# Gate product moved to VectorE, skip to ScalarE, a shorter norm chain and an earlier decayed product in a Mamba-2 mixer

### What is the reference?

```python
x = x + mixer(layernorm(x))     # this part
x = x + ffn_fp4(layernorm(x))   # FP4 weights, RMS norm at the end

# mixer
zxbcdt = u @ W_in.T
z, xBC, dt = ...                              # 1024, 1024 + 64 + 64, 16
dt = softplus(dt + dt_bias)
xBC = silu(conv_b + causal_conv4(xBC))        # four taps
x, B, C = ...                                 # 16 heads of 64
Acum = cumsum(dt * A)                         # in chunks of 64 tokens
y = scan_in_chunks(x * dt, exp(Acum), B, C)   # within chunk, and state from chunk to chunk
y = (y + x * D) * silu(z)                     # skip, gate
y = y * rsqrt(mean(y * y) + eps) * norm_w
return y @ W_out.T
```

### Which lines change?

The gate product goes from GpSimd to VectorE, behind the next chunk's mixing product. The skip product goes from GpSimd to ScalarE, as eight scaled copies for each pair of chunks. The third chunk's decayed product goes from behind the second chunk's conv taps to directly behind the dt chain. Both Newton chains lose one of four rounds. The broadcast of the inverse root goes to another bank (`pS`) and waits for less; one projection tile goes ahead of the wait for the mean square. The normalisation of y, its high and low halves and the waits of the output projection are split in two by columns, and the second tile's normalisation goes behind the first tile's low half and `x_dt`; the last two gate activations go behind the second tile's high half.

```diff
-NLINK = 13
+NLINK = 10
...
-        def rsqrt_rows(s, proj):
-
-            if proj:
-                pe.wait_ge(s_gc, 1 + (s + 2) * 3)
-            pe.wait_ge(s_ms, 1 + s + 1)
+        def rsqrt_rows(s):
+
+            pe.wait_ge(s_state, 1 + (s + 1) * 2 * NC)
             pe.wait_ge(s_diag, 1 + s * NT + NT)
-            last = nc.tensor.matmul(pM[:, 0:T], ones[:], diag[:].rearrange("p t n -> p (t n)"), start=True, stop=True)
+            last = nc.tensor.matmul(pS[:, 0:T], ones[:], diag[:].rearrange("p t n -> p (t n)"), start=True, stop=True)
...
             square_sums(s, proj)
             if proj:
+                tile(s + 1, IN_TAIL[2])
                 wait_dt_b_g(s + 1)
-                tile(s + 1, IN_TAIL[2])
+                x_pair(s + 1, 1 - par, 0, 0)
                 dt_b_g(s + 1, 1 - par)
-                x_pair(s + 1, 1 - par, 0, 0)
-            rsqrt_rows(s, proj)
+            rsqrt_rows(s)
...
+        def skip(s, par, pair):
+            ps = slice(pair * P, (pair + 1) * P)
+            act.wait_ge(s_xp, 1 + s * NC + 2 * pair + 2)
+            for j in range(JT):
+                last = act.activation(xT[par][:, j, ps], xT[par][:, j, ps], ACT.Copy, scale=d_skip[:, j:j + 1])
+            last.then_inc(s_xd, 1)
+
+        def y_hi(s, par, t):
+            for half in range(2):
+                js = slice(half * JT // 2, (half + 1) * JT // 2)
+                act.wait_ge(s_yn, 1 + 2 * s * NT + 2 * t + half + 1)
+                act.activation(y_h[t][:, js, :], xT[par][:, js, t * P:(t + 1) * P], ACT.Copy).then_inc(s_yh, 1)
...
+            y_hi(s, par, 0)
+            if proj:
                 gate_in(s + 1, other, IN_TAIL[3] - NCONV)
-            for t in range(NT):
-                act.wait_ge(s_yn, 1 + s * NT + t + 1)
-                act.activation(y_h[t], xT[par][:, :, t * P:(t + 1) * P], ACT.Copy).then_inc(s_yh, 1)
-                if proj:
-                    gate_in(s + 1, other, JT - 2 + t)
+            y_hi(s, par, 1)
+            if proj:
+                gate_in(s + 1, other, IN_TAIL[4] - NCONV)
+                gate_in(s + 1, other, IN_TAIL[5] - NCONV)
             if proj:
                 decays(s + 1, 0)
+                skip(s + 1, other, 0)
                 decays(s + 1, 1)
...
             if proj:
+                skip(s + 1, other, 1)
                 decays(s + 1, 3)
...
     def gpsimd(pool, head):
-        def skip(s, par, c):
-            cs = slice(c * CHUNK, (c + 1) * CHUNK)
-            pool.wait_ge(s_xp, 1 + s * NC + 2 * (c // 2) + 2)
-            pool.tensor_tensor(xT[par][:, :, cs], xT[par][:, :, cs], d_skip[:, :, None].to_broadcast([P, JT, CHUNK]),
-                               ALU.mult).then_inc(s_xd, 1)
-            pool.wait_ge(s_xd, 1 + s * NC + c + 1)
-
-        def gated(s, par, c):
-            cs = slice(c * CHUNK, (c + 1) * CHUNK)
-            pool.wait_ge(s_ya, 1 + s * NC + c + 1)
-            pool.wait_ge(s_free, 1 + (s + 1) * NPROJ)
-            pool.tensor_tensor(xT[par][:, :, cs], xT[par][:, :, cs], gate[par][:, :, cs], ALU.mult).then_inc(s_y, 1)
-            pool.wait_ge(s_y, 1 + s * NC + c + 1)
...
             for c in range(NC):
-                if c == 0:
-                    skip(s, par, 0)
-                gated(s, par, c)
-                if c + 1 < NC:
-                    skip(s, par, c + 1)
-                if c > 0:
-                    sum_squares(s, c - 1)
-            sum_squares(s, NC - 1)
+                sum_squares(s, c)
...
-            for i in range(4):
+            for i in range(3):
                 link(dve.tensor_tensor(a, rs[:], rs[:], ALU.mult))
...
+        def gated(s, par, c):
+            cs = slice(c * CHUNK, (c + 1) * CHUNK)
+            dve.wait_ge(s_ya, 1 + s * NC + c + 1)
+            dve.wait_ge(s_free, 1 + (s + 1) * NPROJ)
+            dve.tensor_tensor(xT[par][:, :, cs], xT[par][:, :, cs], gate[par][:, :, cs], ALU.mult).then_inc(s_y, 1)
+
+        def y_norm(par, t):
+            ts = slice(t * P, (t + 1) * P)
+            for half in range(2):
+                js = slice(half * JT // 2, (half + 1) * JT // 2)
+                dve.tensor_tensor(xT[par][:, js, ts], xT[par][:, js, ts],
+                                  pS[:, None, ts].to_broadcast([P, JT // 2, P]),
+                                  ALU.mult).then_inc(s_yn, 1)
...
             for c in range(1, NC):
-                if c > 1:
+                if c > (2 if proj else 1):
                     decayed(s, c)
...
                 if c < NC - 1:
                     mix(s, par, c + 1)
+                gated(s, par, c)
                 if proj and c == 1:
                     dt_parts(s + 1, 1 - par)
+                    decayed(s, 2)
                 if proj:
                     convs(s + 1, [LATE[c], IN_CHUNK[c][0]])
...
             if proj:
                 dt_b_g(s + 1, 1 - par)
-                x_dt(s + 1, 1 - par, 0, 0)
...
             dve.wait_ge(s_rb, 1 + s + 1)
-            for t in range(NT):
-                ts = slice(t * P, (t + 1) * P)
-                dve.tensor_tensor(xT[par][:, :, ts], xT[par][:, :, ts], pM[:, None, ts].to_broadcast([P, JT, P]),
-                                  ALU.mult).then_inc(s_yn, 1)
-
-            dve.wait_ge(s_yh, 1 + s * NT + 1)
-            dve.tensor_tensor(y_l[0], xT[par][:, :, 0:P], y_h[0], ALU.subtract).then_inc(s_yl[0], 1)
+            y_norm(par, 0)
+            for half in range(2):
+                js = slice(half * JT // 2, (half + 1) * JT // 2)
+                dve.wait_ge(s_yh, 1 + 2 * s * NT + half + 1)
+                dve.tensor_tensor(y_l[0][:, js, :], xT[par][:, js, 0:P], y_h[0][:, js, :],
+                                  ALU.subtract).then_inc(s_yl[0], 1)
+            if proj:
+                x_dt(s + 1, 1 - par, 0, 0)
+            y_norm(par, 1)
             if proj:
                 x_dt(s + 1, 1 - par, 0, 1)
                 mix(s + 1, 1 - par, 0)
...
             add_skip(s, par, 0)
             mix(s, par, 1)
+            gated(s, par, 0)
...
-NNEWTON = 15
+NNEWTON = 12
```

More of the change, by code:

```diff
@@ L415, in square_sums @@
             last.then_inc(s_ssq, 1)
-        def rsqrt_rows(s, proj):
-            if proj:
-                pe.wait_ge(s_gc, 1 + (s + 2) * 3)
-            pe.wait_ge(s_ms, 1 + s + 1)
+        def rsqrt_rows(s):
+            pe.wait_ge(s_state, 1 + (s + 1) * 2 * NC)
             pe.wait_ge(s_diag, 1 + s * NT + NT)
-            last = nc.tensor.matmul(pM[:, 0:T], ones[:], diag[:].rearrange("p t n -> p (t n)"), start=True, stop=True)
+            last = nc.tensor.matmul(pS[:, 0:T], ones[:], diag[:].rearrange("p t n -> p (t n)"), start=True, stop=True)
             last.then_inc(s_rb, 1)
         def out_proj(s, t, half):
-            pe.wait_ge(s_yl[t], 1 + s + 1)
-            pe.wait_ge(s_yh, 1 + s * NT + t + 1)
+            pe.wait_ge(s_yl[t], 1 + 2 * s + half + 1)
+            pe.wait_ge(s_yh, 1 + 2 * s * NT + 2 * t + half + 1)
             for j in range(half * JT // 2, (half + 1) * JT // 2):
@@ L597, in step @@
                 silu(s + 1, other, 0)
-                act.wait_ge(s_yl[0], 1 + s)
-                act.wait_ge(s_yl[1], 1 + s)
+                act.wait_ge(s_yl[0], 1 + 2 * s)
+                act.wait_ge(s_yl[1], 1 + 2 * s)
             for c in range(1, NC):
@@ L689, in scalar @@
         act.wait_ge(s_olo, JT)
+        act.wait_ge(s_rest, 48)
         decays(0, 0, first=True)
+        skip(0, 0, 0)
         decays(0, 1, first=True)
@@ L695, in scalar @@
         decays(0, 2, first=True)
+        skip(0, 0, 1)
         decays(0, 3, first=True)
@@ L744, in step @@
                 normalise(s + 2)
-            pool.wait_ge(s_yh, 1 + s * NT + 2)
-            pool.tensor_tensor(y_l[1], xT[par][:, :, P:2 * P], y_h[1], ALU.subtract).then_inc(s_yl[1], 1)
+            for half in range(2):
+                js = slice(half * JT // 2, (half + 1) * JT // 2)
+                pool.wait_ge(s_yh, 1 + 2 * s * NT + 2 + half + 1)
+                pool.tensor_tensor(y_l[1][:, js, :], xT[par][:, js, P:2 * P], y_h[1][:, js, :],
+                                   ALU.subtract).then_inc(s_yl[1], 1)
         used = [0]
@@ L820, in rsqrt @@
                 ins = dve.scalar_tensor_tensor(rs[:], b, 1.5, rs[:], ALU.add, ALU.mult)
-                if i < 3:
+                if i < 2:
                     link(ins)
@@ L913, in add_skip @@
             dve.wait_ge(s_yp, 1 + s * NC + c + 1)
-            dve.wait_ge(s_xd, 1 + s * NC + c + 1)
+            dve.wait_ge(s_xd, 1 + s * (NC // 2) + c // 2 + 1)
             dve.tensor_tensor(xT[par][:, :, cs], pY[:, :].rearrange("p (j l) -> p j l", j=JT), xT[par][:, :, cs],
                               ALU.add).then_inc(s_ya, 1)
+        def gated(s, par, c):
[10 more added lines that the diff above has]
+                                  ALU.mult).then_inc(s_yn, 1)
         def x1_tile(s, t):
```

### What did one profiled run look like?

The page is one execution under the profiler, slowest core; times in us unless marked ns, Lnnn a source line. Parts: engine busy times, 40 slices in busy tenths (PEclk is TensorE's granted clock), DMA queues, the critical chain, the costliest instruction groups (busy, mean ns, idle before and its releaser), DMA issues.

```text
span 926.1 us, 14791 instructions
## 1 busy us (share of the span) xinstructions
PE 750.9 (81%) x4955; PEld 438.4 (47%) x4976; DVE 695.7 (75%) x1262; ACT 489.8 (53%) x911; POOL 399.6 (43%) x359
## 2 busy tenths in 40 slices
PE   0357779789689788889789795665679999999997
PEld 0246555565465565566566563321224444444443
DVE  5687697687686885976976978889988767875771
ACT  3664553644544644555546533145566666676651
POOL 6003254253252342442442525236776656566640
PEclk9978888979979989889889989698889999999999
DMA  9024010300300300201101115030000000010012
GB/s 337 34 34 101 3 24 1 93 2 1 95 1 1 93 1 25 71 1 59 35 1 47 25 47 185 0 114 0 0 1 1 1 1 1 1 46 1 1 47 91
DMA packets 16430, 37.59 MB, mean 41 GB/s; under 512 B 3617, under 2 KB 3809, under 8 KB 15329
## 3 DMA queue, kind: packets, MB, share of 16 engines
q1 hardware_dynamic: 16352, 36.59, 13.3%
HBM read 27.41 MB, written 9.18 MB: 40 GB/s over the span
## 4 chain that ended last, share of the span: by engine, by line
PE 59%; DVE 23%; issue 9%; ACT 7%; POOL 1%; DVEq 0%; ACTq 0%; DMA 0%; POOLq 0%
PE pA L327 7%; PE pA L328 7%; PE pA L329 7%; PE f_pQ L1267 7%; PE f_pQ L1268 7%; DVE acc L843 4%; PE f_pD L1280 4%; PE f_pD L1281 4%; PE f_pD L1279 3%; PE pS L406 3%; PE pY L398 2%; PE pE L378 2%; PE pX L387 2%; DVE late L900 1%; DVE late L908 1%
## 5 line engine op out<-in xcount | busy, mean ns | idle before, releaser
L327 PE MATMUL pA<-m_xt_h,early_w_in_h 128*128 128x259 f16 x576 | 172.4, 299 | 50.9 <-DVE early_w_in_l L1021 22.7
L328 PE MATMUL pA<-m_xt_l,early_w_in_h 128*128 128x259 f16 x576 | 170.6, 296 | 0.0
L329 PE MATMUL pA<-m_xt_h,early_w_in_l 128*128 128x259 f16 x576 | 170.1, 295 | 0.0
L1386 POOL TENSOR_TENSOR f_parts_a<-f_parts_a,f_parts_b 128x512 f32<-128x512 f32 x88 | 114.6, 1302 | 115.2 <-DVE f_parts_b L1453 115.2
L843 DVE SCALAR_TENSOR_TENSOR acc<-raw,conv_w,acc 128x256 f32<-128x256 f32 x216 | 114.3, 566 | 15.6 <-ACT raw L540 12.3
L327 PEld LDWEIGHTS pA<-m_xt_h,early_w_in_h 128*128 128x128 f16 x576 | 60.5, 105 | 90.7 <-issue 45.7
L1453 DVE SCALAR_TENSOR_TENSOR f_parts_a<-f_pQ,early_gsc,f_parts_a 128x512 f32<-128x512 f32 x88 | 65.7, 747 | 47.0 <-ACT f_parts_a L1313 40.0
L1313 ACT ACTIVATE f_parts_a<-f_pQ,early_gsc 128x512 f32<-128x512 f32 x88 | 60.4, 686 | 73.4 <-PE f_pQ L1268 72.7
L1267 PE MATMUL f_pQ<-early_w_in_l,early_word 128*128 128x512 f16 x176 | 70.6, 401 | 30.3 <-DVE f_parts_b L1453 14.6
L728 POOL TENSOR_TENSOR late<-late 128x256 f32<-128x256 f32 (+2 forms) x96 | 60.0, 625 | 55.5 <-ACT late L586 49.6
L711 POOL TENSOR_TENSOR early_reused<-early_reused 128x512 f32<-128x512 f32 x16 | 29.8, 1861 | 95.1 <-issue 66.4
(11 more groups left out here) (212 smaller groups left out, 1727.9 us busy)
## 6 DMA issues: line engine op xcount, KB each, us to landing
late<-in_w_in SPq DMA_DIRECT2D x4, 1152.0 KB, 13.8
early_reused<-in_u SPq DMA_DIRECT2D x8, 512.0 KB, 4.8
seg_r<-seg_scratch SPq DMA_DIRECT2D x16, 256.0 KB, 5.2
late<-in_u SPq DMA_DIRECT2D x8, 512.0 KB, 4.1
x_scratch<-late SPq DMA_DIRECT2D x8, 512.0 KB, 2.8
out<-f_o SPq DMA_DIRECT2D x3, 1024.0 KB, 4.3
decay<-in_w_out SPq DMA_DIRECT2D x1, 2048.0 KB, 7.8
early_w_in_h<-x_scratch SPq DMA_DIRECT2D x2, 1024.0 KB, 6.3
```

The source lines that it names most:

```text
L327: nc.tensor.matmul(out, a_h, b_h, start=start, stop=False)
L328: nc.tensor.matmul(out, a_h, b_l, start=False, stop=False)
L329: return nc.tensor.matmul(out, a_l, b_h, start=False, stop=stop)
L1386: pool.tensor_tensor(a, a, part_b[:, gu, G % 2, :], ALU.add).then_inc(s_c, 1)
```

### How fast was the old version?

| | before |
|---|---|
| time, median of 3 runs | 924.18 us (923.16 to 927.2) |
| profiled execution: its time, its span | 927.85 us, 926.1 us |
| granted TensorE clock, mean | 0.915 |
| TensorE matmul busy | 750.9 us (81%) |
| VectorE busy | 695.7 us (75%) |
| ScalarE busy | 489.8 us (53%) |
| GpSimd busy | 399.6 us (43%) |
| chain that ended last | PE 59%, DVE 23%, issue 9%, ACT 7%, POOL 1% |

### Faster or slower?

The edit saved 4.2% of the run time.

The changed kernel takes 885.65 us (median of 4 runs, 883.84 to 888.14) against 923.73 us (the kernel before, now the median of 4): a ratio of 0.9582, 95% interval 0.9548 to 0.9616, 38 us faster. The forecast of 903 us and its range from 890 to 919 us are both above it. The two profiled executions stand a little further apart, 926.1 and 882.1 us of span.

A forecast was written before the change was run, and what follows sets the result against it. It took TensorE to be bounded in mixer steps by short waits on other engines; 3.6 + 1.0 + 0.6 - 1.8 - 1.0 = 2.4 us per step, likely 3, times seven is 21 us: 903 us, 8 in 10 between 890 and 919.

The forecast's parts named there:

- VectorE's old instructions, with gate and skip off GpSimd: Two slow dt chain operations on VectorE: moving gate and skip off GpSimd gives back about 1.07 + 0.74 = 1.8 us.
- gate products on VectorE: Cost on VectorE: about 0.6 us a chunk before the decayed product, and 1.8 us for three more gate products.
- decayed product earlier: Third chunk's decayed product put ahead of the conv taps on VectorE: 2.4 us gained; nearly all the 4 us wait goes.
- projection tile ahead of the wait for the mean square: At the norm, the next tile moved ahead of TensorE's mean-square wait: another 1 us off per step.
- shorter Newton chain: Shortened Newton chain: returns 0.6 us per step.
- later second tile and last gates: Second normalised tile and last gates come later, and the output projection waits for their banks: about 1 us lost per step.
- the conv taps as a possible extra: VectorE's conv taps may also speed up without GpSimd: up to 4 us per step instead of 2.4.

### Why was the prediction wrong?

The direction was right: 38 us were gained where 21 were forecast. In the sum, 2.4 us per step and called likely 3, one term was far too small, what VectorE gets back when GpSimd's products leave its side, and one cost was left out, TensorE's clock. The mean step became 5.7 us shorter. The terms, in us saved per step (means of five steps; the measured column comes from several runs and need not add up):

| term | forecast | measured |
|---|---|---|
| VectorE's old instructions, with gate and skip off GpSimd | 1.8 | 4.0 |
| gate products on VectorE | -2.4 for four | -2.1 for the three up to the mean square |
| decayed product earlier (VectorE's idle time up to the mean square) | 2.4 | 2.0 |
| projection tile ahead of the wait for the mean square | 1.0 | 1.2 |
| shorter Newton chain | 0.6 | 0.7 |
| TensorE's clock, from the mean square to the normalised y | 0 | 1.3 |
| later second tile and last gates | -1.0 | -1.15 |

**The main cause is that VectorE sets the time up to the norm, and its instructions ran longer while GpSimd worked beside them.** From the dt chain to the mean square VectorE was busy 28.8 of 31.75 us in a step before and 26.9 of 27.8 after, although three gate products (2.1 us) had been added: the old instructions gave back about 28.8 - (26.9 - 2.1) = 4.0 us, where the forecast had 1.8. With five products per step put back on GpSimd that nobody reads, and nothing else changed in the kernel after but the order of GpSimd's own sums behind them, VectorE's busy time there rose to 31.4 us and the kernel went from 885.65 to 919.3 us. A step of that kernel whose clock stayed at 1.00 took 66.43 us against 61.97, so the clock does not account for it. The forecast saw the effect, but priced it from two operations of the dt chain, and set the conv taps aside as a possible extra. The trace before already had the price of the taps. Six of them took 2.46 us at 314.20 us, with GpSimd idle, and six took 4.25 us beside its gate and skip products:

```profile
318.53 2.12 POOL L711 TENSOR_TENSOR late<-late 128x512 f32<-128x512 f32 x1 [4.51 <-DVE late L915]
319.45 4.25 DVE L843 SCALAR_TENSOR_TENSOR acc<-raw,conv_w,acc 128x256 f32<-128x256 f32 x6
320.74 1.10 POOL L703 TENSOR_TENSOR late<-late,d_skip 128x512 f32<-128x512 f32 x1
```

The 27 taps up to the mean square fell from 14.8 us to 12.6 in the steps compared:

```profile
L843 DVE SCALAR_TENSOR_TENSOR acc<-raw,conv_w,acc 128x256 f32<-128x256 f32 x27 | 14.8, 590 | 1.4 <-ACT raw L540 1.0
```

(before: busy us, mean ns, idle before them) and after the change

```profile
L842 DVE SCALAR_TENSOR_TENSOR acc<-raw,conv_w,acc 128x256 f32<-128x256 f32 x27 | 12.6, 511 | 0.3
```

The Trainium skill, "SBUF — State Buffer", section "Who interferes with whom", says that a VectorE instruction with two SBUF inputs contends with a GpSimd instruction that reads SBUF. The trace agrees: the same 64x256 operation with two SBUF inputs took 1.49 us beside GpSimd's gate product and 0.41 without it.

**The wait for the decayed product was not worth its length by itself.** The forecast counted the whole shortening of TensorE's wait ahead of the third chunk's state product as time on the path. The wait did fall, from 4.2 to 0.6 us. But with the decayed product moved alone, in the kernel before, the kernel took 921.26 us (ratio 0.9966), only 3 to 4 us less: this wait fell to 1.9 us, the fourth chunk's state product now waited 2.6 us, and the mean square came no earlier. VectorE's idle time up to it fell from 2.9 to 1.7 us, but its busy time rose from 28.8 to 30.2 us with the same instructions, with GpSimd's sums of squares now beside its taps. With gate and skip off GpSimd the same move was worth 12 us (897.42 us without it, 885.65 with it): idle time fell from 2.4 to 0.9 us and busy time did not rise. How much of the 12 us is the clock, which in most steps without the move fell to a mean of 0.94 in that stretch, is open. The two parts of the change need each other.

**The clock of TensorE was left out of the sum.** Before, the granted clock fell in every step: to a mean of 0.69 over 5 us after the 4.2 us wait for the decayed product, and to 0.50, which is 1.2 of 2.4 GHz, over 5 us after two waits of 1.3 and 1.2 us at the norm. After the change a step runs at 1.00. The Trainium skill, "TensorE: Matmul & The Clock Gate", section "What's actually happening", says that the throttled state is the default and activity releases it; the trace agrees, since products that nobody reads, put into these waits on TensorE, kept the clock at 1.00. That alone made the kernel before 908.37 us (ratio 0.983), some 16 us faster, with every instruction of VectorE, ScalarE and GpSimd as it was. From the mean square to the normalised y it shortened the path by 1.33 us per step; up to the mean square, where VectorE sets the time, by 0.34. The clock is thus a second cause and does not replace the first: a kernel at a mean clock of 0.99 in its mixer steps with the old work on GpSimd is still 2.6% slower than the changed one. The shares cannot be added up, since less work on VectorE also shortens the waits after which the clock falls: with the unread products on GpSimd the mean clock of five steps went back from 1.00 to 0.94.

**The tile ahead of the wait for the mean square** was priced at 1 us per step, its wait. Taken back by itself it made the changed kernel 904.17 us. A step whose clock stayed at 1.00 lost 1.2 us, as priced; one whose clock fell to 0.92 lost 4.1. Here too the clock was what the price lacked.

**What held.** The shorter Newton chain was put at 0.6 us; from the mean square to the end of the chain it is 3.10 us before and 2.37 after, 0.7 less. The cost of the later second tile and last gates was put at 1 us; from the first normalised product to the end of the step it is 14.65 us before and 15.80 after, 1.15 more (1.6 more than in the kernel before with its clock kept up, 14.19 us). The gate product was put at 0.6 us on VectorE and took 0.68. The skip on ScalarE takes 2.44 us for two chunks and shows no cost. Behind the one pair of chunks the next exponential starts at 7.71 us of the step instead of 7.42, and the copy after it at 8.99 us in both kernels; behind the other pair the exponential still waits 0.68 us for TensorE. What the other bank and the split normalisation bring was not measured by itself.

### What carries over to other kernels?

Before pricing a wait by its length, follow it to the next hand-over: see how busy the engine waited for is up to there, and what an earlier start sets off on the others. Here a wait cut from 4.2 to 1.9 us per step was worth 3 to 4 us in the whole kernel, because the next product waited instead and GpSimd's sums came to lie beside VectorE's taps; with gate and skip off GpSimd the same edit was worth 12 us. When work leaves GpSimd, price all of VectorE's instructions that ran beside it, by the same shape with and without company, and not the two longest alone. And where the granted clock falls after a wait, count what the slower products behind it cost on the path, and test it with unread products in the wait.

### What did the runs show of the hardware that was not expected?

The clock can fall without a long gap. In the kernel before it fell to 0.50 after two waits at the norm of 1.3 and 1.2 us, with a short sum of squares between them, and in the changed kernel, where the first of them is still there (1.4 us) and a tile fills the second, it stayed at 1.00.

One order of instructions can meet either clock. With the tile put back behind the wait for the mean square, one step ran at 1.00 in 61.06 us and the step before it at 0.92 in 66.05 us, with nearly the same VectorE busy time (48.09 and 48.26 us). Of these 5 us about 2 are not the clock: the steps use two sets of buffers in turn, and alternate between 59.86 and 61.97 us in the changed kernel at 1.00 too. On the same buffers one step took 61.06 us at 1.00 and another 62.29 us at 0.97. What decides between the two was not settled.
